# A first mixture of experts computed by routing instead of densely, in 512-slot blocks beside time mixing

## The diff under test

The 8192 rows are treated in two groups of 8 units. All 16 units are normed first. For each group, VectorE picks each row's two experts, counts the rows of each expert by two matmuls and gives each row two slots; an expert's slots are rounded up to blocks of 512, at most 23 blocks in a group. GpSimd scatters the normed rows into these slots in device memory, with one indirect DMA for a tile of 128 rows and a choice (64 in a group), after the slots have been filled with zeros. TensorE then works 46 blocks, each of one expert, whose 512 KB of weights and 256 KB of rows are loaded for it. Time mixing runs between them, two units to four blocks. The results are stored to device memory and gathered back by GpSimd, again with one indirect DMA for a tile and a choice. The table that would place the finishing of a unit between blocks (`UNIT_TILE`) is empty, so that output projection, sums, second norm and input projection of all 16 units follow the last block. Loops of stages one and two are written out. The cell and the attention are as before.

```diff
+GROUPS = 2
+GU = UNITS // GROUPS
+GT = GU * TILES
+QUADS = GT * 2 // 4 + E - 1
+SLOTS = QUADS * TOK
...
+            sp.wait_ge(sig["zeros_set"], 1)
+            for g in range(GROUPS):
+                z = XS[g].rearrange("(c p r) d -> c p (r d)", c=4, p=P)
+                for c in range(4):
+                    sp.dma_start(z[c], ZEROS).then_inc(zero_filled, 16)
...
+            def load_weights(j):
+                if j % QUADS == 0:
+                    sp.wait_ge(sig["s_expert"], j // QUADS + 1)
+                if j >= 3:
+                    sp.wait_ge(sig["t_out"], j - 2)
+                e = sp.value_load(TILE_EXPERT[0:1, j:j + 1], min_val=0, max_val=E - 1)
+                sp.dma_start(WE[j % 3], A["WE"][bass.ds(e * P, P), :]).then_inc(weights_in[j % 3], 16)
+            def load_rows(j):
+                g, k = divmod(j, QUADS)
+                if j >= 2:
+                    sp.wait_ge(sig["t_tr"], j - 1)
+                if k == 0:
+                    for u in range(GU):
+                        sp.wait_ge(scattered[g * GU + u], 16 * 2 * TILES)
+                sp.dma_start(XI[j % 2], XS[g][k * TOK:(k + 1) * TOK, :].rearrange("(p i) d -> p (i d)", i=TILES))\
+                    .then_inc(rows_in[j % 2], 16)
...
+            for j in range(2):
+                load_weights(j)
+            for j in range(2):
+                load_rows(j)
+            for j in range(GROUPS * QUADS):
+                if j + 2 < GROUPS * QUADS:
+                    load_weights(j + 2)
+                    load_rows(j + 2)
+                if j >= 1:
+                    store_rows(j - 1)
+            store_rows(GROUPS * QUADS - 1)
...
+            def scatter(u):
+                for n in range(u * TILES, (u + 1) * TILES):
+                    for k in range(2):
+                        pool.indirect_dma_start(XS[u // GU][:, :], bass.IndirectOffsetOnAxis(ap=SLOT[:, k, n:n + 1], axis=0),
+                                                XN[:, n, :], None).then_inc(scattered[u], 16)
+            def gather(u):
+                if u == 0 or u == GU:
+                    last = (u // GU + 1) * QUADS - 1
+                    for k in range(2):
+                        pool.wait_ge(rows_out[k], 16 * ((last - k) // 2 + 1))
+                if u >= 8:
+                    pool.wait_ge(sig["c_summed"], u - 7)
+                for i in range(TILES):
+                    for k in range(2):
+                        pool.indirect_dma_start(YG[u % 8][:, k, i, :], None, YS[u // GU][:, :],
+                                                bass.IndirectOffsetOnAxis(ap=SLOT[:, k, u * TILES + i:u * TILES + i + 1], axis=0))\
+                            .then_inc(gathered[u % 8], 16)
+            def row_scale(u):
+                pool.wait_ge(sig["c_var"], u + 1)
+                G.tensor_tensor(RSTD2[:, u % 2, :], VE2[:, u % 2, :], CST[:, C_NHALF:C_NHALF + TILES],
+                                ALU.pow).then_inc(sig["c_rstd"], 1)
+            for g in range(GROUPS):
+                pool.wait_ge(sig["s_slot"], g + 1)
+                if g == 0:
+                    pool.wait_ge(zero_filled, 16 * 4 * GROUPS)
+                for u in range(g * GU, (g + 1) * GU):
+                    pool.wait_ge(sig["r_xn"], u + 1)
+                    scatter(u)
             pool.wait_ge(sig["g_ve"], 1)
-            nc.gpsimd.tensor_tensor(GMS[:, 4, :], GMS[:, 3, :], NSC[:, 1, :], ALU.pow).then_inc(sig["g_rstd"], 1)
-            with pool.Fori(0, UNITS) as u:
-                pool.wait_ge(sig["c_var"], u + 1)
-                rstd_pow(RSTD[:, :], VE[:, :], TILES, sig["c_rstd"])
+            G.tensor_tensor(GMS[:, 4, :], GMS[:, 3, :], NSC[:, 1, :], ALU.pow).then_inc(sig["g_rstd"], 1)
+            for u in range(GU):
+                gather(u)
+            for u in range(GU, UNITS):
+                gather(u)
+                row_scale(u - GU)
+            for u in range(GU, UNITS):
+                row_scale(u)
...
+            def take_inputs(n):
+                w = WKV[n % 2]
+                act.wait_ge(sig["a_proj"], n + 1)
+                if n >= 2:
+                    act.wait_ge(sig["a_done"], n - 1)
+                act_fn(w["K"], PB[1][:, :])
+                act_fn(w["V"], PB[2][:, :])
+                act_fn(w["ER"], PB[0][:, :], ACT.Exp, scale=-1.0).then_inc(sig["a_kv"], 1)
+            def weigh_terms(n):
+                d = pair(WKV[n % 2], "D")
+                act.wait_ge(sig["a_d"], n + 1)
+                act_fn(d[:, 0, :, 1:T], d[:, 0, :, 1:T], ACT.Exp)
+                act_fn(d[:, 1, :, :], d[:, 1, :, :], ACT.Exp).then_inc(sig["a_e"], 1)
+            def copy_tile(j):
+                act.wait_ge(sig["t_tr"], j + 1)
+                if j >= 1:
+                    act.wait_ge(sig["t_hp"], H0C * j)
+                act_fn(XTI, PB[3][:, :]).then_inc(sig["t_xt"], 1)
+            def relu(j, c):
+                act.wait_ge(sig["t_hp"], H0C * j + c + 1)
+                if j >= 1 and c == 0:
+                    act.wait_ge(sig["t_out"], j)
+                act_fn(HID[:, c * TOK:(c + 1) * TOK], PB[4 + c % 2][:, :], ACT.Relu,
+                       bias=BIAS[:, j, c:c + 1]).then_inc(sig["t_h"], 1)
+            def copy_sums(j):
+                act.wait_ge(sig["t_out"], j + 1)
+                if j >= 1:
+                    act.wait_ge(sig["t_back"], j)
+                act_fn(YTI, PB[6][:, :], ACT.Identity, bias=BIAS2[:, j:j + 1]).then_inc(sig["t_yt"], 1)
+            def copy_back(j):
+                act.wait_ge(sig["t_back"], j + 1)
+                if j >= 2:
+                    act.wait_ge(rows_out[j % 2], 16 * (j // 2))
+                act_fn(YI[j % 2], PB[7][:, :]).then_inc(sig["t_y"], 1)
...
+            def finish(u):
+                if u == 0:
+                    scale_batches(0)
+                if u + 1 < UNITS:
+                    scale_batches(u + 1)
+                if 1 <= u < UNITS + 1:
+                    copy_normed(u - 1)
+                if u >= 2:
+                    cell_input(u - 2)
...
+            copy_tile(0)
+            for j in range(GROUPS * QUADS):
+                v, at = after_tile(j)
+                inside = v <= UNITS // 2 - 1
+                if j >= 1:
+                    copy_sums(j - 1)
+                for c in range(2):
+                    relu(j, c)
+                if at == 0 and 2 <= v <= UNITS // 2:
+                    weigh_outputs(2 * v - 1)
+                if inside and at == 1:
+                    take_inputs(2 * v)
+                if inside and at == 2:
+                    take_inputs(2 * v + 1)
+                if inside and at == 3:
+                    logarithm(2 * v + 1)
+                if j >= 1:
+                    copy_back(j - 1)
+                for c in range(2, H0C):
+                    relu(j, c)
+                if j + 1 < GROUPS * QUADS:
+                    copy_tile(j + 1)
+                if inside and at == 1:
+                    weigh_terms(2 * v)
+                if inside and at == 2:
+                    weigh_terms(2 * v + 1)
+                    logarithm(2 * v)
+                if inside and at == 3:
+                    weigh_outputs(2 * v)
+                if j in UNIT_TILE:
+                    finish(UNIT_TILE[j])
+            copy_sums(GROUPS * QUADS - 1)
+            copy_back(GROUPS * QUADS - 1)
+            for u in range(len(UNIT_TILE), UNITS + 2):
+                finish(u)
...
-                hidden(0)
-                hidden(1)
...
-                    pe.wait_ge(sig["b_h"], 1 + u * (E * H0C) + (e + 1) * H0C)
-                    if e >= 2:
-                        pe.wait_ge(sig["b_acc"], 1 + u * E + e - 1)
-                    yb = PB[4 if e % 2 == 0 else 6]
-                    for i in range(TILES):
-                        for c in range(H0C):
-                            last = nc.tensor.matmul(yb[:, i * P:(i + 1) * P],
-                                                    HT[:, e % 2, c * TOK + i * P:c * TOK + (i + 1) * P],
-                                                    W2[:, e * H0C + c, :], start=(c == 0), stop=(c == H0C - 1))
-                    last.then_inc(sig["b_y"], 1)
...
+            def transpose_tile(j):
+                pe.wait_ge(rows_in[j % 2], 16 * (j // 2 + 1))
+                if j >= 1:
+                    pe.wait_ge(sig["t_xt"], j)
+                for i in range(TILES):
+                    last = nc.tensor.transpose(PB[3][:, i * P:(i + 1) * P], XI[j % 2][:, i * P:(i + 1) * P], ident)
+                last.then_inc(sig["t_tr"], 1)
+            def hidden(j, c):
+                if c == 0:
+                    pe.wait_ge(weights_in[j % 3], 16 * (j // 3 + 1))
+                    pe.wait_ge(sig["t_xt"], j + 1)
+                if H0C * j + c >= 2:
+                    pe.wait_ge(sig["t_h"], H0C * j + c - 1)
+                mm(PB[4 + c % 2][:, :], WE[j % 3][:, c * P:(c + 1) * P], XTI, start=True,
+                   stop=True).then_inc(sig["t_hp"], 1)
+            def sums(j):
+                if j >= 1:
```

(293 more changed lines are left out.)

569 lines of the change are left out of this document (253 added, 316 removed).

## The program it belongs to

```python
xn = _layernorm(x)                                  # x: (32, 256, 128)
# time mixing: r, k, v from xn and its shift; a scan over the 256 steps; norm over a group of channels; @ W_o.T
# experts:
logits = xt @ Wr + br                               # (8192, 8)
top_vals, top_idx = jax.lax.top_k(logits, 2)
gate = jax.nn.softmax(jnp.where(mask, logits, -inf))
h = jax.nn.relu(jnp.einsum('td,edh->teh', xt, W1) + b1)   # hidden width 512
y = jnp.einsum('teh,ehd->ted', h, W2) + b2
out = jnp.einsum('ted,te->td', y, gate)
x = x + time_mixing(xn) + out
xn = _layernorm(x)
x = x + L1_attn(xn) + L1_ffn(xn)
```

## Where the time went without the edit

| | |
|---|---|
| time, median of 2 runs | 3958.02 us (3952.57 to 3963.46) |
| the profiled execution | 3951.73 us, span 3949.9 us, mean granted TensorE clock 0.915 |
| first matmul of the expert stage | 384.20 us |
| last sum of the expert stage (X) ends | about 1386 us |
| busy over the whole span | PE 3207.6, DVE 2855.7, ACT 1832.6, POOL 1801.8 us |

### One profiled run, no edit

One profiled execution on the slowest core, in us unless ns is written; L12 is line 12 of the kernel. 1 busy time (PEld: TensorE's weight loads), 2 busy tenths in 40 slices (PEclk: granted clock), 3 DMA queues, 4 the chain that ended last, 5 costly groups with the idle time before them and its releaser, 6 DMA issues. The chain is left out here.

```text
span 3949.9 us, 71032 instructions
## 1 busy us (share of the span) xinstructions
PE 3207.6 (81%) x25924; PEld 2366.8 (60%) x25924; DVE 2855.7 (72%) x5504; ACT 1832.6 (46%) x3106; POOL 1801.8 (46%) x1189
## 2 busy tenths in 40 slices
PE   3432999999999978988989989887767777777678
PEld 1111777777777756766766766665555555555555
DVE  8997222222222279999999999988988888888884
ACT  2121344444444456656666666654444444444431
POOL 0000000000000057777777777767777777676661
PEclk7665999999999989999999999989889988888886
DMA  2000000000000000000000000000000000000001
GB/s 78 0 0 21 1 0 0 0 0 0 0 0 0 0 1 1 2 2 2 2 2 2 2 2 2 12 12 1 1 1 0 0 0 0 0 0 0 0 1 43
DMA packets 13613, 19.21 MB, mean 5 GB/s; under 512 B 920, under 2 KB 10816, under 8 KB 12864
## 3 DMA queue, kind: packets, MB, share of 16 engines
q1 hardware_dynamic: 13376, 16.06, 1.3%
HBM read 11.87 MB, written 4.19 MB: 4 GB/s over the span
## 5 line engine op out<-in xcount | busy, mean ns | idle before, releaser
L421 POOL TENSOR_TENSOR SC<-SC,HT 128x512 f32<-128x512 f32 x512 | 624.7, 1236 | 638.5 <-DVE SC L1096 638.5
L495 ACT ACTIVATE SC<-SC 128x512 f32<-128x512 f32 x512 | 318.3, 622 | 866.3 <-DVE SC L1088 866.3
L828 PE MATMUL PB<-SC,CST 128*128 128x128 f32 x4096 | 556.2, 293 | 165.9 <-POOL SC L427 150.9
L828 PEld LDWEIGHTS PB<-SC,CST 128*128 128x128 f32 x4096 | 513.2, 203 | 278.2 <-POOL SC L427 223.2
L427 POOL TENSOR_TENSOR SC<-SC,HT 128x1024 f32<-128x1024 f32 x256 | 601.4, 2349 | 4.1 <-DVE SC L1096 4.1
L1646 DVE SCALAR_TENSOR_TENSOR X<-PB,GATE,X 128x128 f32 (+1 forms) x512 | 144.2, 344 | 628.3 <-PE PB L1437 628.3
L1331 ACT ACTIVATE HT<-PS,CST 128x512 f32<-128x512 f32 x512 | 346.7, 688 | 499.4 <-PE PS L1402 497.7
L1437 PEld LDWEIGHTS PB<-W,HT 128*128 128x128 f32 x4096 | 478.9, 194 | 40.5 <-issue 38.2
L847 PE MATMUL PB<-W 128*128 128x128 f32 x2048 | 326.5, 325 | 214.5 <-ACT W L495 205.3
L1437 PE MATMUL PB<-W,HT 128*128 128x128 f32 x4096 | 483.7, 278 | 0.0
L238 POOL TENSOR_TENSOR RSTD<-VE,CST 128x4 f32<-128x4 f32 x16 | 16.1, 1007 | 997.0 <-DVE VE L228 997.0
(11 more groups left out here) (282 smaller groups left out, 4643.2 us busy)
## 6 DMA issues: line engine op xcount, KB each, us to landing
W<-in_W SPq DMA_DIRECT2D x2, 2048.0 KB
out<-X SPq DMA_DIRECT2D x16, 256.0 KB, 2.3
QM<-in_W1b SPq DMA_DIRECT2D x1, 1024.0 KB, 4.8
W<-in_W2b SPq DMA_DIRECT2D x1, 1024.0 KB, 4.7
X<-in_x SPq DMA_DIRECT2D x1, 512.0 KB, 4.4
WC<-in_WC SPq DMA_DIRECT2D x1, 264.0 KB
WA<-in_WA SPq DMA_DIRECT2D x1, 256.0 KB, 2.4
CST<-in_CST SPq DMA_DIRECT2D x1, 253.0 KB, 2.5
```

What stands on the lines that cost most here:

```text
L421: G.tensor_tensor(v3(rows(BS, h)), v3(rows(St, h)), half_bj(BT[:, st, :], h), ALU.mult).then_inc(sig["bs_ready"], 1)
L495: return nc.scalar.activation(dst, src, fn, **kw)
L828: last = mm(SUMS.rearrange("p (i l) -> p i l", l=4), ident, pq[:, :, 4 * m:4 * m + 4], start=(m == 0), stop=(m == NS // 4 - 1))
```

## Measured

Run time went down by 15.9%.

The changed kernel takes 3325.33 us (median of 2 runs, 3321.66 to 3329.0) where the one before took 3958.02 us: a ratio of 0.8409, 95% interval 0.8376 to 0.8443. The forecast of 3410 us, with a range of 3320 to 3560, held it near its lower end.

A forecast was written before the change was run, and what follows sets the result against it. The prediction took TensorE to bound the blocks, with VectorE's time mixing beneath. It summed 150 + 525 + 155 = 830 us for what took 1389, plus 10 us of joints, ending at about 3410 us, range 3320 to 3560.

The forecast's parts named there:

- 46 blocks instead of 128 dense pairs of unit and expert: Expert stage: 128 pairs at 7.3 us, some 940 us, removed; 46 blocks at 9.4 us in their place.
- the two stages, one bound by VectorE and one by TensorE: First layer: VectorE's time mixing, about 18 us a unit, fits beneath TensorE's floor of 520 us for blocks and projections.
- the price of a block: TensorE's blocks: 7.2 us for eight matmuls plus 2.2 us for two groups of transposes, 9.4 us each.
- 50 us for four blocks and two units: Block stage with time mixing beneath: 50 us for each four blocks and two units, 350 us for 28 blocks.
- 175 us for the last 18 blocks: Block stage after the first 28 blocks: the other 18 take 175 us.
- 525 us: Whole stage of 46 blocks with projections: 350 us for 28 blocks plus 175 us for the other 18.
- The time ahead of the first block: Before the blocks: 75 us for zeros, loads and set-up, then 75 us for 64 scatters at 1.2 us, 150 us together.
- the 6 us with which the forecast saw the kernel turn slower: Scatters and gathers: an indirect DMA takes 6 us, 380 us bare for each 64, total about 4150 us; slower 0.02.
- The finishing behind the blocks: After the last block: eight units at GpSimd's 11 us, eight at about 7 us, with latency 155 us.
- the first group's gathers: Gathers of the first group wait for the batch norm but hide under the last eleven blocks.
- the 10 us for joints: First layer: 10 us of joints added to the 830 us sum of its stages.

## Afterwards

### Why the prediction was right on the whole, and where it was off

**The main cause: 46 blocks instead of 128 dense pairs of unit and expert, and this was predicted.** Before, all 8 experts worked on all 16 units of 512 rows, 128 pairs of about 7.0 us each on TensorE, 897 us in all (in the trace before, the hidden products of one pair start at 1366.81 us, the products back at 1370.24, the next pair at 1373.82). After, two experts of each row are worked in 46 blocks of 512 slots. A block costs more than a pair did, 7.76 us, so it is the count that gains. The row of the next pair:

```profile
1373.82 3.60 PE L1402 MATMUL PS<-SC,W 128*128 128x512 f32 x8
```

With time mixing put ahead of the blocks again, so that none of it ran beneath them, the kernel took 3477 us: 481 of the 633 us gained were still there. In that run the blocks took 358.4 us, and from the first block to the last unit's second norm 531 us passed (375.4 to 906.1), where the dense stage, to the same norm, had taken 1005 us (384 to 1389). What routing adds ahead of the blocks cost nothing there: they began at 375 us, the dense stage at 384.

**The second cause: time mixing beneath the blocks, 152 us.** The prediction said that the two stages, one bound by VectorE and one by TensorE, would fit over each other. They do: TensorE was busy 432.10 of 432.95 us while the blocks ran. With the reciprocals of time mixing left out, VectorE was busy 45 us less in that stage and its length changed by 1 us, so TensorE sets it and VectorE does not, though VectorE was busy some 45 of each 50 us in the stage's main part. Time mixing alone, ahead of the blocks, took 278 us. The overlap is not worth all of them: zeros, slot numbers and scatters keep the first block until 145 us, 48 us after time mixing could begin, and the 84 products of 14 units' projections, 0.86 us each, now stand in the stream of the blocks (72 us).

**The step that missed: the price of a block, 9.4 us forecast, 7.8 us measured.** The prediction added durations of rows: 3.60 us for four products and 1.11 us for four transposes. Neither is what the instructions cost in a full stream. Products overlap their successor, and from start to start four take 3.44 us, as the rows before already showed (1366.81 to 1370.24). The 1.11 us of transposes were read at the end of the stage, behind 5 us of idle time of TensorE, where the granted clock was 0.50, the lower level, 1.2 GHz (the third figure from the end in this stretch of the trace before):

```profile
1389.00:1400.00 11.00, 7.60 (x88) 5.31 (x92) 4.41 (x20) 3.82 (x7) 1.21 (x2) 0.50 0.01 1
```

In the stream, at the upper level of 2.4 GHz, four last 0.60 us and start 0.43 us before the next product. So of the 1.6 us too many in a block, about 1.0 come from the lower clock (two groups, 1.11 instead of 0.60 us) and the rest from taking durations for distances. Ten empty blocks more lengthened the stage by 77.45 us, which confirms 7.7 us each. 46 times the 1.6 us make 74 us. Most of the other 18 us are a margin that nothing used: 50 us for four blocks and two units, where the forecast's own prices add up to 48.4, and 175 us for the last 18 blocks, where they give 169. So 525 us were forecast where 433 were taken, a little more than the whole error of 85 us.

**The time ahead of the first block: 150 us forecast, 145 measured, by luck.** The forecast gave 75 us to the zeros and 75 us to 64 scatters; the first was too long and the second too short. The zeros were taken at 4.8 us for each MB, the rate of one transfer that ran alone; eight in a row, with some small loads behind them, kept the DMA engines full at 426 to 429 GB/s between 20 and 40 us. The engines were almost idle from 50 us on (share 0.05 from 50 to 52 us), just before the slot numbers, which the first scatter really waited for, were ready at 51.6 us:

```profile
51.37 0.20 DVE L1758 CAST SLOT<-W 128x64 uint32<-128x64 f32 x1
51.87 1.20 POOL L1341 DMA_INDIRECT slots_in<-RX,SLOT  x1 [12.46 <-DVE SLOT L1758]
```

The zeros were only some 2 us from setting the time: with a fifth more of them (28 blocks in each group instead of 23) the first scatter started 4 us later. The scatters then took longer than forecast, 91 instead of 75 us to the first row loads at 142.5 us. An indirect DMA starts every 1.26 us when undisturbed (0.96 us and 0.30 us of issue), close to the 1.2 us estimated and far from the 6 us with which the forecast saw the kernel turn slower, but some took up to 2.63 us; these longer ones add about 9 us. GpSimd's and VectorE's timelines there:

```profile
115.73 2.63 POOL L1341 DMA_INDIRECT slots_in<-RX,SLOT  x1 [0.30 <-issue]
118.67 2.15 POOL L1341 DMA_INDIRECT slots_in<-RX,SLOT  x1 [0.31 <-issue]
121.12 0.96 POOL L1341 DMA_INDIRECT slots_in<-RX,SLOT  x1 [0.30 <-issue]
...
118.10 0.69 DVE L1844 TENSOR_TENSOR SC<-QM,RAW 128x512 f32<-128x512 f32 x1
118.70 0.69 DVE L1846 SCALAR_TENSOR_TENSOR SC<-SC 128x512 f32<-128x512 f32 x1
119.30 0.69 DVE L1848 TENSOR_TENSOR SC<-SC 128x512 f32<-128x512 f32 x1
119.90 3.35 DVE L1850 RECIPROCAL SC<-SC 128x512 f32<-128x512 f32 x1
```

The long ones lie beside operations of VectorE, mostly on 512 columns, most of which read two inputs, and the first at 0.96 us again beside the reciprocal, which reads one. Not every such pair is slow: the scatter at 126.38 us took 0.97 us beside a scan of two inputs, and those between 78 and 84 us took 0.96 us beside two-input operations on 256 columns. The Trainium skill, GPSIMD Engine Reference, section Specifications, says that the two engines share their way into SBUF and contend when VectorE has two inputs there; the trace agrees in part, as just said, and no run separated the two, so this cause is not shown. For the landing of a transfer, the page DMA: Bandwidth & Descriptors of the Trainium skill, section Anatomy of one DMA, gives about 2.0 us and the bytes over 436 GB/s; for the 64 KB of a scatter that makes an estimate of 2.15 us, and the trace has a median of 2.3 us.

**The finishing behind the blocks: 155 us forecast, 177 measured.** Two parts again. Here a unit gets its output projection, its sums, its second norm and the input projection of the next layer. The first eight units go at the pace of GpSimd, which issues eight gathers and one power for a unit, as forecast: this half took 90 us (581.3 to 671), with VectorE busy 44 us of it. The last eight were forecast at 7 us and took 10.2 us each. What the forecast left out is a ring through TensorE. Its order is output projection of a unit, transposes of the unit before, input projection of the one before that; and the transposes wait for a norm that VectorE makes only after its sums. One turn of the changed kernel (L1618 is the output projection, L1627 the transposes, L1634 the input projection, L1881 and L1888 the sums, L1908 the norm):

```profile
702.55 0.69 DVE L1881 TENSOR_TENSOR X<-X,PS 128x512 f32<-128x512 f32 x1 [4.54 <-PE PS L1618]
703.28 2.31 DVE L1888 SCALAR_TENSOR_TENSOR X<-HT,SC,X 128x128 f32<-128x128 f32 x8
...
707.09 1.11 DVE L1908 TENSOR_SCALAR RX<-X,SC 128x128 f32<-128x128 f32 x4
...
708.26 1.11 PE L1627 MATMUL PS<-CST,RX 128*128 128x128 f32 x4 [5.74 <-DVE RX L1908]
709.17 1.91 PE L1634 MATMUL PS<-SC,WIN 128*128 128x512 f32 x2
...
710.87 1.85 PE L1618 MATMUL PS<-WA,SC 128*128 128x128 f32 x8
...
712.77 0.69 DVE L1881 TENSOR_TENSOR X<-X,PS 128x512 f32<-128x512 f32 x1 [4.56 <-PE PS L1618]
```

VectorE works 5.6 us, then stands for 4.56 us until TensorE has done three steps in a row, and TensorE idles 5.74 us in turn. With the output projection issued one unit ahead and nothing else changed, these units took 5.9 us each and the whole kernel 3302 us. The forecast also let the first group's gathers end beneath the last blocks; they began at 507 us, when the batch norm was ready, and ended some 8 us after the last block.

**Taken together:** 150 + 525 + 10 + 155 = 840 us were forecast, the 10 us for joints that no stage needed, for what ended at 756 us. The 22 us too few in the finishing hid part of the 107 us too many elsewhere, so the total came nearer than its parts. The direction, the two causes and the engine that would bound the blocks were right; the miss is the price of TensorE's instructions, read from durations instead of starts and, for the transposes, from a row at the lower clock.

### What to carry to other kernels

Price an engine that pipelines by the distance between starts in a full stream, never by the duration of a row, and look up the granted clock of the stretch a row is from: four transposes lasted 1.11 us at a clock of 0.50, and in the stream, at 1.00, 0.60 us with 0.43 us to the next start. When work is moved behind a loop, follow one unit through every engine's program order: a ring of three engines costs the sum of their steps, and one instruction group issued earlier can open it. When two stages with different limits are laid over each other, test which of them bounds by taking work from the other one.

### What the runs showed of the hardware

- Indirect DMAs of 128 rows of 512 bytes occupied GpSimd for 0.96 us each plus 0.30 us of issue, 1.26 us from start to start; beside some operations of VectorE, mostly on 512 columns and with two inputs, up to 2.63 us.
- A 128x512 product in float32, two entries in the trace, starts every 0.86 us at the full clock, and a 128x128 float32 transpose every 0.11 us (four in 0.43 us). Four that stood alone at a granted clock of 0.50 lasted 1.11 us.
- One transfer of 1 MB alone landed in 4.8 us; eight of 1472 KB in a row, with small loads behind them, moved 426 to 429 GB/s between 20 and 40 us.
